# Turning x by VectorE in squares in the cell stage, with half of the masks on GpSimd

**Trace summary.** One profiled execution on the slowest core, in us unless ns is written; L12 is line 12 of the kernel. 1 busy time (PEld: TensorE's weight loads), 2 busy tenths in 40 slices (PEclk: granted clock), 3 DMA queues, 4 the chain that ended last, 5 costly groups with the idle time before them and its releaser, 6 DMA issues. The chain is left out here.

```text
span 2035.0 us, 36748 instructions
## 1 busy us (share of the span) xinstructions
PE 1980.6 (97%) x11520; PEld 1681.7 (83%) x11520; DVE 1678.0 (82%) x3301; ACT 1229.3 (60%) x2444; POOL 585.2 (29%) x655
## 2 busy tenths in 40 slices
PE   6999999997999999999999999999997999999998
PEld 4788888886988888888988888888885777777777
DVE  7888888875888888888888888888887888888875
ACT  5878888784544444453544444444543877778776
POOL 3212222201242424242433434242423221222210
PEclk9999999999999999999999999999997999999999
DMA  4544444444555565656464655656563244444431
GB/s 165 119 104 122 115 115 122 103 112 142 160 168 179 151 186 155 183 159 178 151 176 153 172 169 156 185 153 184 157 188 112 83 104 104 116 113 121 103 83 63
DMA packets 339136, 284.00 MB, mean 140 GB/s; under 512 B 246960, under 2 KB 255680, under 8 KB 327184
## 3 DMA queue, kind: packets, MB, share of 16 engines
q1 hardware_dynamic: 333584, 273.55, 47.7%
q10 hardware_dynamic: 5328, 9.52, 1.5%
q0 software_dynamic: 176, 0.34, 0.0%
HBM read 169.83 MB, written 84.15 MB: 125 GB/s over the span
## 5 line engine op out<-in xcount | busy, mean ns | idle before, releaser
L455 DVE TENSOR_TENSOR ffn_h_lo<-ffn_hb,ffn_h_hi 128x512 fp32r<-128x512 f32 x512 | 351.1, 686 | 87.8 <-ACT ffn_h_hi L360 76.1
L356 ACT ACTIVATE ffn_hb<-ffn_hb,w_b 128x512 f32<-128x512 f32 x512 | 336.7, 658 | 70.1 <-PE ffn_hb L496 60.5
L360 ACT ACTIVATE ffn_h_hi<-ffn_hb 128x512 fp32r<-128x512 f32 x512 | 307.0, 600 | 16.2
L897 ACT ACTIVATE cell_wt<-cell_wt,cell_cols 128x128 f32<-128x128 f32 x512 | 159.5, 392 | 27.3 <-DVE cell_wt L1070 27.3
L301 POOL TENSOR_TENSOR ffn_veps<-ffn_mv,ln_eps 128x4 f32<-128x4 f32 x30 | 6.1, 204 | 581.7 <-DVE ffn_mv L385 581.7
L802 POOL TENSOR_TENSOR cell_state_bd<-cell_state,w_head_mask 128x260 f32<-128x260 f32 x126 | 76.8, 631 | 294.3 <-DVE cell_state L1109 261.8
L1264 PE MATMUL cell_wb<-vo_hi,cell_xt_hi 128*128 128x512 f32 x384 | 158.0, 412 | 0.8 <-ACT cell_og L877 0.7
L1266 PE MATMUL cell_wb<-vo_lo,cell_xt_hi 128*128 128x512 f32 x384 | 150.9, 393 | 0.0
L1265 PE MATMUL cell_wb<-vo_hi,cell_xt_lo 128*128 128x512 f32 x384 | 150.0, 391 | 0.0
L1264 PE MATMUL cell_wb<-cell_xt_hi,qk_hi 128*128 128x256 f32 x512 | 143.0, 279 | 0.0
L1266 PE MATMUL cell_wb<-cell_xt_lo,qk_hi 128*128 128x256 f32 x512 | 142.7, 279 | 0.0
(11 more groups left out here) (198 smaller groups left out, 5860.9 us busy)
## 6 DMA issues: line engine op xcount, KB each, us to landing
cell_d_wide<-cell_d_scratch SPq DMA_DIRECT2D x32, 1024.0 KB, 5.3
ffn_moved<-ffn_xn SPq DMA_DIRECT2D x448, 64.0 KB, 2.3
cell_k_stack<-cell_k_scratch SPq DMA_DIRECT2D x96, 256.0 KB, 6.0
cell_q_stack<-cell_q_scratch SPq DMA_DIRECT2D x96, 256.0 KB, 8.2
x_after_ffn<-out_buffer SPq DMA_DIRECT2D x16, 1024.0 KB, 3.8
x_first<-x_after_ffn SPq DMA_DIRECT2D x32, 512.0 KB, 9.2
out_buffer<-x_after_ffn SPq DMA_DIRECT2D x32, 512.0 KB, 4.1
cell_q_scratch<-cell_q_parts SPq DMA_DIRECT2D x32, 512.0 KB, 2.8
```

What stands on the lines that cost most here:

```text
L356: nc.scalar.activation(bank[:, :], bank[:, :], ACT.Gelu_apprx_tanh, bias=b1[:, j:j + 1]).then_inc(gelu_done, 1)
L360: nc.scalar.activation(h_hi[:, j % RING], bank[:, :], ACT.Copy).then_inc(h_hi_done, 1)
L455: nc.vector.tensor_tensor(h_lo[:, j % RING], h_bank[j % RING][:, :], as_f32(h_hi[:, j % RING]), ALU.subtract)\
L897: last = nc.scalar.activation(wt[:, g, j, c], wt[:, g, j, c], ACT.Exp, bias=cols[:, n.parity, c, r:r + 1])
```

**Starting point.**

| what | value |
|---|---|
| time, median of 3 runs | 2035.34 us (2033.99 to 2035.82) |
| profiled execution: time / span | 2036.78 / 2035.0 us |
| PE, DVE, ACT, POOL busy over the span | 97%, 82%, 60%, 29% |
| one cell step, 1006.85 to 1039.85 us: PE busy | 33.00 us of 33.00 |
| the same step: DVE, ACT, POOL busy | 28.77, 15.22, 11.76 us |
| the same step: granted TensorE clock, DMA share | 1.00, 0.58 |

**Reference program.**

```python
x = x + 0.5 * ffn(layernorm(x), U1, V1, b1, U2, V2, b2)
x = x + mlstm(layernorm(x), Wq, Wk, Wv, Wog, Wi, bi, Wf, bf, ln_w, ln_b, Wout)
x = x + 0.5 * ffn(layernorm(x), U1, V1, b1, U2, V2, b2)

def mlstm(x, ...):                       # 8 heads, keys of 32, values of 64
    q, k, v, o = x @ Wq.T, x @ Wk.T, x @ Wv.T, x @ Wog.T
    i, f = soft_cap(x @ Wi.T + bi), soft_cap(x @ Wf.T + bf)
    # step by step over the tokens of a sequence
    m_new = maximum(f_t + m, i_t)
    C = exp(f_t + m - m_new) * C + exp(i_t - m_new) * outer(k_t, v_t)
    n = exp(f_t + m - m_new) * n + exp(i_t - m_new) * k_t
    h_t = (q_t * scale) @ C / (maximum(abs(q_t * scale @ n), exp(-m_new)) + 1e-6)
    return (sigmoid(o) * (layernorm(h) * ln_w + ln_b)) @ Wout.T
```

**Patch.** Normalised x of step n + 2 (from x number 3 on) is not turned by TensorE. ScalarE issues sixteen transfers that put 32x32 squares in place, ten of them behind its first v_evac and six behind e_d_evac; VectorE then transposes inside the squares (turn_squares) behind attend(n, 1, 0), and xt_hi and xt_lo are made from the SBUF copy. x is loaded and normalised one step earlier. The addition of the mask for the second group of heads goes from VectorE to GpSimd, the copy of the columns (cols) from VectorE to ScalarE. The residual x shares a buffer with the output, so that its load waits for the store.

```diff
@@ -620,7 +620,13 @@
         d_wide = sb("d_wide", [P, H, TOK])
         d_scratch = nc.dram_tensor("cell_d_scratch", [H, TOK], F32, kind="Internal").ap()
         x_ln = this.x[:, :, :].rearrange("p (u c) d -> p u c d", u=2)
-        x_res, y_out = weights["out_buffer"][:, 0:2], weights["out_buffer"][:, 2:4]
+        y_out, moved = weights["out_buffer"][:, 0:2], weights["out_buffer"][:, 2:4]
+        SQ = 32
+        squares = moved.rearrange("p j (k a i) -> p (j k) a i", a=P // SQ, i=SQ)
+        by_k = moved.rearrange("p j (k t) -> p k j t", k=KD)
+        squares_of = [x_ln[:, u].rearrange("p j (k a i) -> p (j k) a i", a=P // SQ, i=SQ) for u in range(2)]
+        xf = [x_ln[:, u].rearrange("p j d -> p (j d)").rearrange("p (k t) -> p k t", k=KD) for u in range(2)]
+        MOVES = 16 * (P // SQ) ** 2
         xt_hi, xt_lo = sb("xt_hi", [P, KD, TOK], F32R), sb("xt_lo", [P, KD, TOK], F32R)
         stats, mv, veps, rstd = sb("stats", [P, 2, 6]), sb("mv", [P, 2, 2]), sb("veps", [P, 2]), sb("rstd", [P, 2])
...
-            def spread_d(n):
+            def spread_d(n, front=False):
                 sp.wait_ge(S["chain"], n.count(CHAIN, D_SUMMED))
                 sp.dma_start(d_scratch, d_sum[:, :]).then_inc(S["d_written"], 16)
                 sp.wait_ge(S["d_written"], n.count(16, 16))
                 for j in range(HG):
                     sp.dma_start(e_d[j * DK:(j + 1) * DK, n.parity],
                                  d_scratch.rearrange("(g j) t -> j g t", j=HG)[j].partition_broadcast(DK)).then_inc(S["e_d_loaded"], 16)
+                if not front:
+                    sp.wait_ge(S["e_second_done"], n.count(1))
                 sp.dma_start(d_wide[:, :, :].rearrange("p h t -> p (h t)"), d_scratch.rearrange("h t -> (h t)").partition_broadcast(P))\
                     .then_inc(S["d_wide_loaded"], 16)
 
@@ -739,11 +747,12 @@
                     sp.wait_ge(S["s_done"], n.count(4, 4))
                     read_both(n + 1)
                 if ln:
-                    sp.wait_ge(S["turned"], (n + 1).count(2, 2))
-                    load_ln(n + 3)
+                    sp.wait_ge(S["xt_lo_done"], (n + 2).count(2, 2))
+                    load_ln(n + 4)
                 sp.wait_ge(S["y_done"], n.count(2, 2))
                 sp.dma_start(part(n, dst), y_out[:, :, :]).then_inc(stored, 16)
                 if res:
+                    sp.wait_ge(stored, n.count(16, 16))
                     load_res(n + 1)
 
             sp.wait_ge(*stored_before)
...
@@ -809,20 +820,32 @@
                 pool.wait_ge(S["h_veps_done"], n.count(2, c + 1))
                 nc.gpsimd.tensor_tensor(h_rstd[:, :], h_veps[:, :], minus_half[:, 0:1], ALU.pow).then_inc(S["h_rstd_done"], 1)
 
+            def second_exponents(n, first=False):
+                pool.wait_ge(S["d_wide_loaded"], n.count(16, 16))
+                if not first:
+                    pool.wait_ge(S["a_done"], n.count(4))
+                nc.gpsimd.tensor_tensor(wt[:, 1].rearrange("p j c t -> p (j c) t"),
+                                        d_wide[:, HG:2 * HG].rearrange("p j (c t) -> p (j c) t", c=2),
+                                        mask[:, :].unsqueeze(1).broadcast_to([P, 2 * HG, C]), ALU.add).then_inc(S["e_second_done"], 1)
+
             def front(n):
+                second_exponents(n, first=True)
                 out_gate(n, 0, first=True)
                 out_gate(n, 1, first=True)
 
-            def step(n, ahead, ln_ahead):
-                if ln_ahead:
+            def step(n, ahead, ln_ahead, third, first):
+                if first:
                     x_rstd(n + 2)
                 spread(n, 0)
                 h_rstd_of(n, 0)
+                if third:
+                    x_rstd(n + 3)
                 if not ahead:
                     following.deviation(nc, pool)
                 h_rstd_of(n, 1)
                 if ahead:
                     spread(n, 1)
+                    second_exponents(n + 1)
                     for c in range(2):
                         out_gate(n + 1, c, last=not ln_ahead)
...
                     nc.scalar.activation(xt_hi[:, 2 * b:2 * b + 2], xt_bank[b][:, :], ACT.Copy).then_inc(S["xt_hi_done"], 1)
 
+            def turn_from_squares(n):
+                act.wait_ge(S["og_mm"], n.count(2))
+                for b in range(2):
+                    act.wait_ge(S["turned"], n.count(2, b + 1))
+                    nc.scalar.activation(xt_hi[:, 2 * b:2 * b + 2], xf[n.parity][:, 2 * b:2 * b + 2], ACT.Copy)\
+                        .then_inc(S["xt_hi_done"], 1)
+
+            def move_squares(n, part):
+                if part == 0:
+                    act.wait_ge(S["xn_done"], n.count(2, 2))
+                pairs = [(a, b) for a in range(P // SQ) for b in range(P // SQ)]
+                for a, b in (pairs[:10], pairs[10:])[part]:
+                        act.dma_start(squares[b * SQ:(b + 1) * SQ, :, a], squares_of[n.parity][a * SQ:(a + 1) * SQ, :, b])\
+                            .then_inc(S["squares_moved"], 16)
+
...
 
             def e_cols(n):
+                act.wait_ge(S["rows_turned"], n.count(1, 1))
+                nc.scalar.activation(cols[:, n.parity], gb[:, 256:256 + 2 * ROWS].rearrange("p (c r) -> p c r", c=2), ACT.Copy)\
+                    .then_inc(S["cols_done"], 1)
...
@@ -948,19 +989,25 @@
                         staging.high(act, i)
                 if ahead:
                     v_evac(n + 1, 0)
+                    if ln_ahead and not first:
+                        move_squares(n + 2, 0)
                     og_evac(n + 1, 0)
                     e_cols(n + 1)
                     og_finish(n + 1, 0)
                     v_evac(n + 1, 1)
                     e_d_evac(n + 1)
+                    if ln_ahead and not first:
+                        move_squares(n + 2, 1)
                 hot_evac(n, 0)
                 if ahead:
                     new_evac(n + 1)
...
-                if ln_ahead:
+                if first:
                     turn(n + 2)
+                elif ln_ahead:
+                    turn_from_squares(n + 2)
                 if ahead:
                     og_evac(n + 1, 1)
...
+                        .then_inc(S["xt_lo_done"], 1)
+
+            def turn_squares(n):
+                dve.wait_ge(S["squares_moved"], (n + -3).count(MOVES, MOVES))
+                for b in range(2):
+                    ks = slice(2 * b, 2 * b + 2)
+                    nc.vector.transpose(xf[n.parity][:, ks].rearrange("p k (j t) -> p k j t", j=2), by_k[:, ks]).then_inc(S["turned"], 1)
+
+            def turn_from_squares(n):
+                for b in range(2):
+                    dve.wait_ge(S["xt_hi_done"], n.count(2, b + 1))
+                    ks = slice(2 * b, 2 * b + 2)
+                    nc.vector.tensor_tensor(xt_lo[:, ks], xf[n.parity][:, ks], as_f32(xt_hi[:, ks]), ALU.subtract)\
                         .then_inc(S["xt_lo_done"], 1)
 
...
             def residual(n, c):
                 if c == 0:
                     dve.wait_ge(S["res_loaded"], n.count(16, 16))
-                    dve.wait_ge(stored, n.count(16))
                 dve.wait_ge(S["y_mm"], n.count(2, c + 1))
-                nc.vector.tensor_tensor(y_out[:, c], wb[c][:, :], x_res[:, c], ALU.add).then_inc(S["y_done"], 1)
+                nc.vector.tensor_tensor(y_out[:, c], wb[c][:, :], y_out[:, c], ALU.add).then_inc(S["y_done"], 1)
 
...
+            def step(n, ahead, ln_ahead, third, first):
                 if not n.offset:
                     for i in OUT_PARTS[0:2]:
                         staging.low(dve, i)
                 if not ahead:
                     last_step(n)
                     return
-                exponents(n, 1)
                 attend(n, 0, 0)
-                if ln_ahead:
+                if first:
                     x_stats(n + 2)
                 q_low(n + 1)
                 attend(n, 0, 1)
-                if ln_ahead:
+                if first:
                     x_moments(n + 2)
                 k_low(n + 1)
                 gate_chain(n + 1)
                 attend(n, 1, 0)
-                if ln_ahead:
+                if first:
                     x_norm(n + 2)
+                elif ln_ahead:
+                    turn_squares(n + 2)
                 normalise(n, 0)
-                cols_evac(n + 1)
                 update_state(n, 0)
                 k_weighted(n + 1)
                 h_statistics(n, 0)
@@ -1203,15 +1256,21 @@
                 if not n.offset:
                     for i in OUT_PARTS[2:]:
                         staging.low(dve, i)
+                if third:
+                    x_stats(n + 3)
                 normalise(n, 1)
+                if third:
+                    x_moments(n + 3)
                 h_statistics(n, 1)
                 hot_evac(n, 0)
                 h_moments()
                 gated(n, 1)
-                if ln_ahead:
+                if first:
                     turn(n + 2)
+                elif ln_ahead:
```

(42 more changed lines are left out.)

**Outcome.** Slower: a run takes 30.0% more time than it did.

The changed kernel took 2646.45 us, median of 4 runs (2639.06 to 2651.84), beside 2035.58 us for the kernel before on the same chip: a ratio of 1.3001, 95% interval 1.2961 to 1.3040. It is 611 us slower.

A forecast was written before the change was run, and what follows sets the result against it. TensorE was taken to bound the cell stage, busy all of a 33 us step. A loss of 14 us a step, 29 times, gave 406 us, or 2441 us; a little added for the clock made 2450 us, range 2350 to 2560.

The forecast's parts named there:

- The direction and the main cause: Cell stage: VectorE stops at turn_squares, ahead of normalise, for moves issued behind v_proj, closing a serial loop; slower, chance 0.94.
- 10 to 12 of idle time ahead of the numerator: In each cell step the numerator starts 10 to 12 us late, behind issues, landing, two transposes and normalise.
- a little: TensorE idles long enough each step to lose its clock; VectorE's chain hides part, so only a little is added.
- The landing of the last move: In each cell step the last move takes 2.3 to 4.5 us to land, before two transposes and normalise.
- The later transposes wait another 2 to 4 us: VectorE's work queued behind normalise, x_stats included, makes later transposes wait another 2 to 4 us.
- busy a third of the time: Cell stage: one mask addition moves from VectorE to GpSimd, which is busy a third of the time; no cost given.
- the case in which nothing waits: Cell stage: only the saved TensorE work counts; 29 steps give back about 25 us, 2012 us.
- everything lands in time, so it gets faster: Rival: moves land before VectorE asks for them, so only saved TensorE work counts, 2012 us; chance of faster 0.04.

**Why the prediction had the cause right and the size wrong.**

**The direction and the main cause held.** The prediction said that VectorE would stop ahead of normalise (the division that ends the attention of the first chunk) for moves that ScalarE issues only behind the last product that TensorE can do without normalise. That wait is the main cause of the measured outcome. With the moves and the wait left out the kernel took 2160.99 us for 2646.45, 485 of the 611 us; with the wait alone put behind the gating it took 2273.02 us. In the traced step TensorE stood idle for 13.74 us in it.

**The size missed.** Forecast were 14 us a step (10 to 12 of idle time ahead of the numerator, 2 to 4 of waits for VectorE's queue) and 2450 us, at most 2560. Measured are 21 us a step (54.0 for 33.0) and 2646 us: 13.9 us idle ahead of the numerator, 2.4 us of other waits, and about 4.4 us of low clock (estimated from the busy time of two kernels). The terms that were mis-sized or left out:

- The clock was named rightly and priced at almost nothing: "a little", 9 us in the whole sum (2450 for 2441), as VectorE's chain was to hide it. In the traced step TensorE was granted 0.50 behind the idle time until about 1232 us, and work that takes 3.71 us took 7.10: 3.4 us. Over the whole stage TensorE was busy for 37.5 us a step, and for 33.2 us in the kernel without moves and without the mask on GpSimd, whose clock was 1.00. That is about 126 us over 29 steps, the largest term that was missing. The Trainium skill, "TensorE: Matmul & The Clock Gate", Part 1, describes two states of the clock, full and half; the rows at 1.00 and 0.50 are these (2.4 and 1.2 GHz).
- The landing of the last move was mis-sized. It was put at 2.3 to 4.5 us, from the feed-forward stages, where these moves run with little beside them. In the cell 1.5 MB of loads for the next scores (the stacks of q and k), released in the same place, are in flight with them. The last of the six moves was issued at about 1214.2 us and VectorE went on at 1220.17, 6.0 us later; the median of the six was 7.0 us. With these loads held back until the squares were turned the median was 2.0 us (one traced step of each kernel) and the kernel took 2530.43 us: 116 us of the loss.
- A step of the loop was left out. The numerator waits not only for normalise but also for GpSimd's copy of the state into blocks, which comes behind VectorE's state update. It started at 1223.17 us and took 1.20 us, so TensorE began at 1224.52 and not at about 1222.9 us: 1.6 us a step.
- "The later transposes wait another 2 to 4 us" for VectorE's queue did not come true in the traced step: TensorE went into the second transposes of h without a wait at 1237.40 us; VectorE had its operand ready at 1235.55 us. At the full clock TensorE would have been there 3.4 us earlier, and would have waited. VectorE's and ScalarE's longer queues cost elsewhere, in waits of TensorE for the low part of x, for the residual and for the output gate: 67 us in 28 steps, 2.4 us a step. That this lies within the 2 to 4 us is luck.
- GpSimd's share was dismissed ("busy a third of the time"). With the mask addition back on VectorE the kernel took 2599.14 us, 47 us less, and the normalisation of x, 1500 ns an instruction for 540 in the changed kernel, was back at 535 ns. Without moves the same edit gave 67 us (2160.99 to 2094.17) although the normalisation stayed at 1509 ns in the median; there the product q_d fell from 2.28 to 1.15 us, and TensorE's wait for the residual behind it from 2.0 to 0.9 us a step.

**What the change promised was not reached even without its moves.** The prediction put the case in which nothing waits at 2012 us. Without moves, and with the mask back on VectorE too, the kernel took 2094.17 us: TensorE lost its 0.8 us of transposes, but VectorE got two transposes (1.3 us) and the normalisation in a place beside GpSimd's work, was 90% busy, and TensorE waited 1.7 us a step. The rival "everything lands in time, so it gets faster" was wrong beyond the moves. Which part of the new order and the longer list costs these last 59 us stays open.

**What to carry to other kernels.**

Before a transfer is put between two engines, follow the loop: who must have done what before the transfer is issued, and does that one wait, however indirectly, for the engine that waits for the transfer? Here one in-order wait in the wrong place joined four engines in a ring, and moving that one call gave back 373 us. The source of the moves had been ready early: one x was normalised by 1245.81 us, its first move was issued at 1252.81 and its last six from 1263.35 us. Issuing all sixteen ahead of the product that the ring runs through was not tried. Price a landing by the traffic of the stage in which it runs, and an idle stretch of TensorE by its length plus the half-clock work behind it.

**What the runs showed of the hardware.**

- Not only the long idle time was followed by the half clock: in one step of the kernel without moves a wait of 2.01 us, with TensorE busy before and after, was followed by windows at a clock of 0.64 and 0.51, some 4 us in all. A wait of 1.65 us in the changed kernel and one of 0.92 us with the mask back on VectorE too were followed by windows at 1.00.
- An in-place subtract and multiply of VectorE on 128x512 f32 in SBUF took 540 ns with GpSimd idle and 1500 ns beside GpSimd's elementwise products. The low part of x took 682 ns an instruction in the kernel before, where one operand came from PSUM, also beside GpSimd's work; in the changed kernel, with both from SBUF, it took 684 to 2904 ns, 1110 in the median. The same operation with both operands in SBUF took 673 ns in the median in the feed-forward stages. The Trainium skill, "SBUF — State Buffer", section "SBUF: two separate sides", says that VectorE operations in a two-port mode, or with two SBUF inputs against a GpSimd operation that reads SBUF, share a port pair with GpSimd as a lock held for a whole instruction. The long instructions of the traced steps all ran beside GpSimd's work, which agrees; no run here tells a lock from another kind of sharing.
- Issuing one move of 32 KB kept ScalarE's queue for 0.63 us (median 632 ns), as on SyncE's queue in the feed-forward stages (629 ns), and ScalarE did no other work during the last nine of the ten. They stand where it was idle for 5.67 us anyway (6.14 us now). TensorE waited 0.7 us a step for the output gate behind them (19.3 us in 28 steps), and 0.25 us without any moves (6.2 us in 25 steps).
